# Adjoint chunks in quarters of two banks, and two recurrences one behind the other

**Trace summary.** One profiled execution on the slowest core, in us unless ns is written; L12 is line 12 of the kernel. 1 busy time (PEld: TensorE's weight loads), 2 busy tenths in 40 slices (PEclk: granted clock), 3 DMA queues, 4 the chain that ended last, 5 costly groups with the idle time before them and its releaser, 6 DMA issues. The chain is left out here.

```text
span 4856.4 us, 105646 instructions
## 1 busy us (share of the span) xinstructions
PE 3730.8 (77%) x40048; PEld 2340.2 (48%) x40048; DVE 3019.1 (62%) x7688; ACT 1656.7 (34%) x2804; POOL 1124.5 (23%) x1747
## 2 busy tenths in 40 slices
PE   6883676788678688777787868777787862999994
PEld 5882575777567433434435353444435351333331
DVE  3258968766884317666766757666766754555555
ACT  2231424252244103233242323233242321555552
POOL 2000100000000012414122242414122233344442
PEclk9886777777766798888898989888898985999997
DMA  3110000101000230000000000000000001422224
GB/s 148 52 17 2 5 18 8 19 20 32 6 8 24 68 98 5 14 6 14 6 4 11 6 14 5 14 6 14 5 4 11 6 13 51 121 84 82 83 84 128
DMA packets 221881, 159.87 MB, mean 33 GB/s; under 512 B 166524, under 2 KB 187787, under 8 KB 219956
## 3 DMA queue, kind: packets, MB, share of 16 engines
q1 hardware_dynamic: 197240, 117.75, 9.1%
q0 software_dynamic: 20736, 27.45, 1.8%
q10 hardware_dynamic: 3456, 8.39, 0.5%
HBM read 106.34 MB, written 47.70 MB: 32 GB/s over the span
## 5 line engine op out<-in xcount | busy, mean ns | idle before, releaser
L2445 DVE TENSOR_TENSOR moe_hid<-moe_act,moe_ps 114x512 f32<-114x512 f32 x432 | 296.9, 687 | 336.6 <-ACT moe_act L2406 325.6
L1739 ACT ACTIVATE attn_probs<-attn_ps 128x1024 f32<-128x1024 f32 x320 | 300.4, 939 | 505.3 <-PE attn_ps L1423 503.5
L1423 PE MATMUL attn_ps<-attn_q2BD,attn_qk 64*128 64x512 f32 (+1 forms) x1280 | 344.6, 614 | 122.7 <-DVE halves L1996 80.4
L721 POOL MEMSET halves<- 32x48 f32 (+1 forms) x800 | 103.8, 130 | 1370.2 <-PE orth_ps L561 1336.9
L2346 PE MATMUL moe_ps<-moe_xT,moe_W 64*114 64x512 f32 x1728 | 414.6, 611 | 1.4 <-ACT moe_xT L2395 1.4
L1410 PE MATMUL attn_ps<-halves,attn_qk 64*128 64x512 f32 (+1 forms) x1280 | 358.0, 648 | 29.3 <-DVE halves L1984 18.6
L2463 POOL DMA_INDIRECT returned<-moe_y,moe_reply x288 | 275.7, 957 | 434.5 <-DVE moe_y L2434 304.1
L1330 POOL TENSOR_TENSOR attn_probs<-attn_probs,halves 128x512 f32<-128x512 f32 x128 | 148.8, 1168 | 905.7 <-ACT attn_probs L1739 905.3
L1316 POOL DMA_INDIRECT sent<-attn_parcel,attn_place_i x288 | 296.1, 1028 | 128.3 <-issue 82.4
L631 PE MATMUL orth_ps<-orth_tap,orth_Wt 32*128 32x58 f32 x5120 | 247.0, 365 | 81.9 <-DVE halves L824 35.7
L2406 ACT ACTIVATE moe_act<-moe_ps 114x512 f32<-114x512 f32 x432 | 258.1, 597 | 144.1 <-PE moe_ps L2346 135.9
(11 more groups left out here) (302 smaller groups left out, 7568.2 us busy)
## 6 DMA issues: line engine op xcount, KB each, us to landing
moe_W<-w SPq DMA_DIRECT2D x72, 342.0 KB
moe_W<-w SPq DMA_DIRECT2D x72, 171.0 KB
moe_x<-sent SPq DMA_DIRECT2D x72, 130.0 KB
sum_got<-returned SPq DMA_DIRECT2D x16, 512.0 KB, 4.4
orth_Wt<-w_taps SPq DMA_DIRECT2D x6, 1024.0 KB, 4.9
dft_tab<-dft SPq DMA_DIRECT2D x1, 4640.0 KB, 21.1
spectrum<-dft_spec SPq DMA_DIRECT2D x5, 928.0 KB
orth_E<-spectrum SPq DMA_DIRECT2D x20, 232.0 KB, 4.5
```

The costliest lines, as they stand in the source:

```text
L1423: last = pe.matmul(pair_banks("score", n)[:, r, late * 2 * P:4 * P], tile_of(q, 1, j)[half], q2BD[half, (TILES2 * q + t) % 2, late:2, :, : ...
L1739: act.activation(probs[:, u % RP, :, late:2].rearrange("p b i h t -> p b (i h t)"), pair_banks("score", u)[:, :, late * 2 * P:4 * P], ACT.Exp,
L2445: dve.tensor_tensor(hid[:, j % 2, c, :], act1[:, c % 3, :], ps[0:EHC, 2 * (c % 3) + 1, :], ALU.mult).then_inc(S["hid_done"], 1)
```

**Old kernel.**

| what | value |
|---|---|
| median of three runs | 4872.05 us |
| profiled execution, its own time / its span | 4858.16 us / 4856.4 us |
| TensorE busy over the span | 3730.8 us (77%) |
| VectorE busy | 3019.1 us (62%) |
| ScalarE busy | 1656.7 us (34%) |
| GpSimd busy | 1124.5 us (23%) |
| first gate row (L2118) of the first and of the last turn, seven turns apart (16 rows in all) | 2071.4 us and about 3981.4 us, so 273 us a turn |
| mean granted TensorE clock | 0.829 of full speed |

**Computes.**

```python
# block 1, at each of 34 x 18 frequencies
wfft = vH @ vfft                                   # 63 x 63, plus eps * eye
ortho = I - 2.0 * (vfft @ jnp.linalg.solve(wfft, vH))
zfft = W @ xfft                                    # then the inverse transform, x = x + z
...
# block 2, 16 sequences of 1024 tokens, 64 wide, 4 heads
parallel_repr = layer_norm(x + attn_out, ln1_g, ln1_b)
seq = linear_recurrence(parallel_repr, rq_w, rq_b, rk_w, rk_b, rv_w, rv_b, ro_w, ro_b)
seq_repr = layer_norm(parallel_repr + seq, ln2_g, ln2_b)
gate = jax.nn.sigmoid(jnp.concatenate([parallel_repr, seq_repr], axis=-1) @ cg_w + cg_b)
merged = gate * parallel_repr + (1.0 - gate) * seq_repr
ffn = gelu(merged @ ffn_w1 + ffn_b1) @ ffn_w2 + ffn_b2
return layer_norm(merged + ffn, ln3_g, ln3_b)
...
def linear_recurrence(...):                        # Q, K: elu + 1 of linear maps
    S = jnp.cumsum(jnp.einsum('bthd,bthm->bthdm', K, V), axis=1)
    Z = jnp.cumsum(K, axis=1)
    out = einsum(Q, S) / (einsum(Q, Z) + EPS_REC)
    return out.reshape(B, T, D) @ ro_w + ro_b
```

**Patch.** The adjoint chunks that stand among the update steps are made in quarters, two banks and two row stripes each, at four places of the slot. In the attention stage the lists of TensorE, ScalarE and VectorE behind the softmax are put in another order: the recurrence of sequence 0 stands among the feature products of sequence 1, and the output, gate and feed-forward chain of sequence 0 among the recurrence of sequence 1. The instructions are the same, but the variance is issued in two parts (centred, squares) for some tiles, and the prefix sums of the states are one sequence at a time.

```diff
 def among(s, n):
     chunks = AMONG.get(s, [])
-    at = [(1, 3, 5, 7)] if len(chunks) == 1 else [(0, 1, 2, 3), (5, 6, 7, 8)]
+    at = [(0, 1, 2, 3, 5, 7)] if len(chunks) == 1 else [(0, 1, 1, 2, 3, 4), (4, 5, 5, 6, 7, 8)]
     for (g, c), places in zip(chunks, at):
-        if n in places:
-            k = places.index(n)
-            yield ("make", "use")[k // 2], g, c, k % 2
+        for k, place in enumerate(places):
+            if place == n:
+                yield ("make", g, c, k) if k < 4 else ("use", g, c, k - 4)
...
+            def make_quarter(g, c, k):
+                phase = PHASES.index(("H", g))
...
+                half, rows = k // 2, (2 * (k % 2), 2 * (k % 2) + 1)
+                for r in rows:
+                    free(("H", g, c, 4 * half + r))
+                for m in range(8):
+                    for r in rows:
+                        key = ("H", g, c, 4 * half + r)
+                        out = ps[:, bank_of(key), 0:2 * FI * 8].rearrange("q (f c m) -> q m c f", c=2, m=8)
+                        last = pe.matmul(out[:, m],
+                                         Wt[stripe(r), 8 * half + m, :],
+                                         tap[stripe(r), phase % 2, :, FI * c:FI * c + FI], start=True, stop=True)
+                        if m == 7:
+                            last.then_inc(filled, 1)
...
                             if what == "make":
-                                make("H", g_, c_, 0, (k,))
+                                make_quarter(g_, c_, k)
...
# TensorE, behind the softmax
                 sums(0)
+                own_scores(0, 0)
                 pe.wait_ge(SQ[1]["prT_ready"], b + 1)
                 turned_times(1, prT, "rq", 0, 2, "rec_ps")
                 turned_times(1, prT, "rq", 1, 3, "rec_ps")
+                own_scores(0, 1)
+                replies(0, 1)
                 turned_times(1, prT, "rk", 0, 1, "rec_ps")
                 turned_times(1, prT, "rk", 1, 0, "rec_ps")
+                own_scores(0, 2)
+                replies(0, 2)
                 pe.wait_ge(SQ[1]["relu_done"], 4 * b + 2)
                 times(1, prT, "rv", 2, "rv_ps")
+                own_scores(0, 3)
+                replies(0, 3)
                 turn_keys(1)
+                replies(0, 4)
                 sums(1)
-                for m in range(PAIRS + 1):
-                    for q, S in both:
...
+                own_scores(1, 0)
+                turn_of(0, r_out, "r_ready", PT * b + PT, "rt_ps")
+                own_scores(1, 1)
+                output_product(0)
+                replies(1, 1)
+                own_scores(1, 2)
+                replies(1, 2)
+                own_scores(1, 3)
+                replies(1, 3)
+                turn_of(0, sr, "sr_ready", b + 1, "srt_ps")
+                replies(1, 4)
+                gate_product(0)
+                turn_of(1, r_out, "r_ready", PT * b + PT, "rt_ps")
+                output_product(1)
+                turn_of(0, mg, "mg_ready", b + 1, "mt_ps")
+                ffn_in(0)
+                turn_of(1, sr, "sr_ready", b + 1, "srt_ps")
+                gate_product(1)
+                turn_of(1, mg, "mg_ready", b + 1, "mt_ps")
+                ffn_in(1)
...
# ScalarE
-                turned_out(b, rT, 0, "rt_ps", "rT_ready")
-                turned_out(b, srT, 0, "srt_ps", "srT_ready")
...
+                one_out(0, rT, "rt_ps", "rT_ready")
+                one_out(0, srT, "srt_ps", "srT_ready")
+                one_out(1, rT, "rt_ps", "rT_ready")
+                tanh_of(0)
+                one_out(0, mT, "mt_ps", "mT_ready")
+                one_out(1, srT, "srt_ps", "srT_ready")
+                tanh_of(1)
+                gelu_of(0)
+                one_out(1, mT, "mt_ps", "mT_ready")
+                gelu_of(1)
...
# VectorE
+                sum_states(0)
+                own_out(0, 0)
+                own_out(0, 1)
+                elu_out(1, 0)
+                elu_out(1, 1)
+                replies_out(0, 1)
+                own_out(0, 2)
+                elu_out(1, 2)
+                elu_out(1, 3)
+                replies_out(0, 2)
+                own_out(0, 3)
+                values_out(rv, 2, "rv_ps", "rv_ready", "rv", both[1:])
+                spread(0, "elu_done", 4 * b + 4, "q_spread", both[1:])
+                replies_out(0, 3)
+                dve.wait_ge(SQ[0]["t_in"], 16 * b + 32)
+                variance(0, t)
+                replies_out(0, 4)
+                sum_states(1)
+                own_out(1, 0)
+                dve.wait_ge(SQ[1]["t_in"], 16 * b + 32)
+                centred(1, t)
+                own_out(1, 1)
+                squares(1)
+                normed(0, h, 5 * b + 4).then_inc(SQ[0]["h_ready"], 1)
+                replies_out(1, 1)
+                own_out(1, 2)
+                residual(0, "seq_ps", 2)
+                centred(0, x)
+                replies_out(1, 2)
+                own_out(1, 3)
+                squares(0)
+                normed(1, h, 5 * b + 4).then_inc(SQ[1]["h_ready"], 1)
+                replies_out(1, 3)
+                normed(0, sr, 5 * b + 5, "ln2").then_inc(SQ[0]["sr_ready"], 1)
+                replies_out(1, 4)
+                gate_in(0)
+                residual(1, "seq_ps", 2)
+                centred(1, x)
+                merge(0)
+                squares(1)
+                normed(1, sr, 5 * b + 5, "ln2").then_inc(SQ[1]["sr_ready"], 1)
+                gate_in(1)
+                merge(1)
                 for q, S in both:
                     residual(q, "f2_ps", 3)
```

More of the change, by code:

```diff
@@ L336, in psum_fills @@
                     if what == "make":
-                        for r in range(CL):
-                            yield s, ("H", g_, c_, 4 * k + r), "act"
+                        for r in range(2):
+                            yield s, ("H", g_, c_, 2 * k + r), "act"
                     else:
@@ L616, in pivot_out, with make @@
                 last.then_inc(x_ps, 1)
-            def make(kind, g, c, buf, halves_=(0, 1)):
+            def make_quarter(g, c, k):
+                phase = PHASES.index(("H", g))
+                if c == 0:
+                    pe.wait_ge(tap_in[phase % 2], 16 * (phase // 2 + 1))
+                    pe.wait_ge(w_in, 16 * weight_loads(phase))
+                half, rows = k // 2, (2 * (k % 2), 2 * (k % 2) + 1)
[10 more added lines that the diff above has]
+                            last.then_inc(filled, 1)
+            def make(kind, g, c, buf):
                 k = PHASES.index((kind, g))
@@ L623, in make @@
                     pe.wait_ge(w_in, 16 * weight_loads(k))
-                for half in halves_:
+                for half in range(2):
                     for r in range(CL):
@@ L1605, in sums, with own_scores @@
                     last.then_inc(SQ[q]["kv_ps"], 1)
+                def own_scores(q, m):
+                    S = SQ[q]
+                    if m == 0:
+                        pe.wait_ge(S["q_spread"], HEADS * b + HEADS)
+                    else:
+                        pe.wait_ge(S["ia_ready"], PAIRS * b + m)
+                    for c in (2 * m, 2 * m + 1):
+                        for r in range(2):
+                            half = slice(2 * HP * r, 2 * HP * (r + 1))
+                            last = pe.matmul(bank(q, r)[:, c % 2 * 2 * P:(c % 2 + 1) * 2 * P], tile_of(q, 1, c)[half],
+                                             BD[half, q, c, 2 * r:2 * r + 2, :].rearrange("p h t -> p (h t)"),
+                                             start=True, stop=True)
+                    last.then_inc(S["ia_ps"], 1)
@@ new lines, in replies @@
+                def replies(q, m):
+                    S = SQ[q]
+                    pe.wait_ge(S["ia_ready"], PAIRS * b + m)
+                    if m == 1:
+                        pe.wait_ge(S["state_ready"], b + 1)
+                    for d in (2 * m - 2, 2 * m - 1):
+                        if d >= 2:
+                            pe.wait_ge(S["r_ready"], PT * b + d - 1)
+                        dst = out_heads(bank(q, 2 + d % 2))
+                        for h_ in range(HEADS):
+                            at = d * VW + h_ * (DH + 1)
+                            last = pe.matmul(dst[:, h_, 0:VN], intra[(m - 1) % 2][:, q, d % 2, h_, :], rv[:, q, at:at + VN],
+                                             start=h_ == 0, stop=d == 0 and h_ == HEADS - 1)
+                        if d:
+                            last = pe.matmul(dst[:, :, 0:DH + 1], tile_of(q, 0, d),
+                                             state[:, q, d, :].rearrange("p (h n) -> p h n", h=HEADS),
+                                             start=False, stop=True)
+                        last.then_inc(S["ro_ps"], 1)
@@ new lines, in turn_of, with output_product, gate_product, ffn_in @@
+                def turn_of(q, src, ready, count, filled):
+                    wait_apart(pe, SQ[q][ready], count, G["apart"])
+                    turn_one(b, q, src, 0, filled)
```

(76 more changed lines are left out.)

**Estimate beforehand.** It took VectorE to pace the filter stage, and VectorE and TensorE to wait for each other late in attention turns. From 4872 us it took 80 (attention) and 8 (filter), about 4784 us, range 4730 to 4850.

**Outcome.** Slower: a run takes 0.54% more time than it did.

The kernel with the change took 4899.62 us, the median of 16 runs (4870.70 to 4928.53), beside 4873.11 us before (16 runs, 4857.65 to 4889.43): a ratio of 1.0054, 95% interval 1.0039 to 1.0069. It is about 26 us slower. The profiled execution of after has a span of 4868.9 us, 12.5 us more than that of before, and lies at the fast end of its runs; so its rows tell where time went, and the timed runs tell how much.

What follows compares the result with a forecast made beforehand.

Steps and rivals of the forecast that it cites:

- 8 us gained were forecast: Filter stage: quarters take two banks, seven in all, so TensorE waits less before the chunk fills; 8 us gained.
- the way to the other side: Quarters' fills take twice their time: filter stage loses 40 us, attention stage gains nothing, 4912 us; slower had chance 0.09.
- VectorE paces the slots: Filter stage: VectorE sets the slots' pace, so only 8 us are gained from TensorE's 35.7 + 14.8 us of waits.
- most of that wait only moves to other lines: Filter stage: most of TensorE's 35.7 + 14.8 us wait before the fills reappears elsewhere; update products wait 69.2 us likewise.
- 80 us gained were forecast: Attention stage: 10 us off each of eight turns by laying one sequence's work into the other's waits, 80 us.
- 7 us a turn off the stretch up to the merge: Attention stage: 7 us saved each turn before the merge by overlapping the two sequences' recurrences and chains.
- 3 us off the wait behind it: Attention stage: VectorE's 10.48 us wait for the second feed-forward product shortens by 3 us a turn.
- The recurrences end about when they did: Attention stage: both recurrences still need the same nearly full TensorE stretch (19.25 of 20 us), so their end hardly moves.
- From there on only one sequence's chain is left: Attention stage: after the recurrences only one sequence's chain remains, its gate wait exposed; part of the 7 us a turn.

**Why the prediction was wrong.**

The prediction was 4784 us, 4730 to 4850, and faster; the kernel takes 4899.62 us, 0.54% slower than before. Both terms of its sum failed, one in its sign.

**The filter stage: 8 us gained were forecast, some 14 us are lost.** The prediction saw that a half of a chunk needs four banks beside five that are in use, out of seven, and that a quarter needs two. That was right: the idle time before the chunks' fills fell by 47.8 us. What it left out of its sum is that a quarter keeps two row stripes (of 32 partitions each) busy where a half keeps four; it named this only as the way to the other side. The products that became quarters took 156.8 us of TensorE and 90.3 before. Over all chunks the balance, 62.9 us more work less 47.8 us of waiting, is 15 us, and with the quarters alone the kernel took 4889.56 us, 1.0030 of before (1.0013 to 1.0046), 14 us more. (That the two come so close is in part chance, as the end of the stage scatters by 16.6 us between traces of the same instructions.) This longer time of the quarters' products is the main cause of the measured outcome, 14 of the 26 us. It is shown by one more kernel: with the old halves at their old places, and only their products issued two stripes at a time, the kernel took 1.0134 of before (1.0094 to 1.0174), the products 72.8 us more. The steps "VectorE paces the slots" and "most of that wait only moves to other lines" failed with it. TensorE idled 390.4 us of the stage before and 344.4 us with the quarters alone (1435 less 1044.6 us busy, 1469 less 1124.6): the wait went, and longer products took its place. Over the stage of the kernel before the two engines are busy alike (TensorE 1044.6 us, VectorE 1025.5 us, of 1435), and VectorE waits for TensorE's products: its main update reads 78.6 us before and 118.9 us with the halves two stripes at a time, its reads of the third panel's update 77.3 us before and 95.1 us with the quarters alone. Neither engine paces the slots alone, so work added to TensorE shows.

At a granted clock of 0.50 the 64 products of a half took 3.68 us on four stripes in turn and 6.29 us on two, 1.71 times as long. The Trainium skill, page "TensorE: Matmul & The Clock Gate", Part 3, says that loading weights overlaps with running products only where the row group differs, and has four tiles of 32 rows, with 512 columns, at 3.07 times the rate of one. The rows agree in direction.

The prediction's case for the other side, at 4912 us, came nearest. It had the fills at twice their time, and a quarter's products took 1.9 times as long each at one clock; but it had 40 us lost in this stage, and the waiting that the quarters save leaves 14. It had nothing gained in the attention stage, because a single sequence's recurrence waits for VectorE at each of its steps; such waits are there (1.98 us ahead of the last replies), but beside them the order of TensorE's list costs some 3 us a turn, as follows.

**The attention stage: 80 us gained were forecast, nothing is there.** With the new order alone the kernel took 0.9997 of before (0.9972 to 1.0022). The forecast had 7 us a turn off the stretch up to the merge and 3 us off the wait behind it. Marks on VectorE's timeline in all eight turns (seven for the last column) give the means:

| us a turn | first feature to last replies | from there to the merge | merge to the next turn's keys |
|---|---|---|---|
| before | 64.3 | 26.6 | 21.2 |
| the change | 67.1 | 23.4 | 19.7 |
| new order alone | 67.1 | 24.0 | 20.9 |
| new order alone, replies ahead of the transposes | 62.3 | 24.5 | 21.7 |

- "The recurrences end about when they did": they end 2.8 us later. TensorE stands for 5.1 us of each turn, because the first sequence's transposes are next in its list and wait for VectorE's norm, while the second sequence's last replies stand behind them. The replies could have started after 1.98 us, so some 3 us of this are the order's doing. The 6.2 us after the stand run at a granted clock of 0.50. With the two lines exchanged the kernel takes 0.9938 of before (0.9914 to 0.9962), and the recurrences end 4.8 us earlier than in the change. That is worth 3.6 us a turn, and so even then not the 10 us of the forecast. The prediction read the waits of each engine, and not where the new list puts a late operand ahead of ready work.
- "From there on only one sequence's chain is left, 7 us less": the mechanism was right, the size was not. The chain is 3.2 us shorter. One sequence's chain has the same steps in line as two have: the second gate is still waited for 3.55 us, where before the two took 4.17 and 0.57 us, and waits that the other sequence's work had covered come to light (2.34 us for the first gate, 1.75 us for the norm's factor from GpSimd).
- "3 us off the 10.48 us wait": it is 10.00 us. The second feed-forward products of the first sequence stand in TensorE's list behind the second sequence's chain; they could not use the time that was freed. And the first feed-forward products of one sequence take 3.78 us alone, where both together took 5.54 us: either sequence's products come close behind an idle stretch of TensorE (4.75 and 3.79 us) and run wholly at a granted clock of 0.50, where the pair had a mean of 0.66.

The parts do not quite add up: 1.0030 and 0.9997 make 1.0027, and the whole change is at 1.0054 (1.0039 to 1.0069). The intervals of the two parts (about 0.17% and 0.25% to either side) leave room for that, and no run here settles whether the two parts also disturb one another.

**What to carry to other kernels.**

A smaller piece of work that fits the free buffers is a gain only if it keeps as many parts of the engine busy: cut along the dimension that is not the concurrent one, or price the piece by its busy time over its count, at one granted clock, with the waits that it removes on the other side of the sum. When two chains are laid into one in-order list, look for each place where an operation that waits for another engine stands ahead of one that is ready; one such place cost here 0.59% of the kernel (0.9997 beside 0.9938), all that the rearrangement brings without it. Before believing a stage's change in one pair of traces, compare that stage in traces of kernels that do not touch it.

**What the hardware showed beside this.**

When two row stripes take turns in place of four, 64 products of 32 rows took 6.29 us in place of 3.68, both at a granted clock of 0.50, 1.71 times as long. Cut into pieces of 32 products that stand apart they took 1.9 times as long each: 3.56 us a piece at 0.50, and 1.89 us at 1.00, where 64 on four stripes took 2.01. Over the whole stage the ratio is smaller, 87 and 50 ns each, as more of the pieces met the higher clock (a mean of 0.64 over them, 0.58 over the halves). An idle stretch of 5.1 us on TensorE at the end of the recurrences was followed by 6.2 us at a granted clock of 0.50, in each of eight turns, and the same eight products took 1.86 us there and 1.10 us at 1.00 where the list ran on after 1.98 us of idling. The filter stage, with the same instructions, ended at 1654.6, 1665.1 and 1671.2 us in three traces, and the attention stage's turns took 1896.9 and 1916.7 us in two, a scatter as large as the effects that were looked for.
